# Moving VectorE's residual additions and its tables by tile and slot in a kernel of four conditional layers

**Profile.** One profiled execution on the slowest core, in us unless ns is written; L12 is line 12 of the kernel. 1 busy time (PEld: TensorE's weight loads), 2 busy tenths in 40 slices (PEclk: granted clock), 3 DMA queues, 4 the chain that ended last, 5 costly groups with the idle time before them and its releaser, 6 DMA issues.

```text
span 77.9 us, 2086 instructions
## 1 busy us (share of the span) xinstructions
PE 67.8 (87%) x480; PEld 57.8 (74%) x480; DVE 49.8 (64%) x182; ACT 44.7 (57%) x150; POOL 45.1 (58%) x143
## 2 busy tenths in 40 slices
PE   4999997999689999999999999999999999994000
PEld 4975595878579999999999998976245999993000
DVE  3968988662931254666666775666698067897920
ACT  0343599748429465767677664333737498887500
POOL 5991657065059267777777784444492056779770
PEclk9999999999999999999999999999999999999955
DMA  0590599976831454463233340000000000012132
GB/s 1 148 204 15 161 313 287 292 173 203 268 102 55 147 207 129 105 189 120 96 124 140 123 147 4 4 0 0 0 0 0 8 0 0 0 34 59 32 78 67
DMA packets 7924, 7.86 MB, mean 101 GB/s; under 512 B 1991, under 2 KB 5033, under 8 KB 7913
## 3 DMA queue, kind: packets, MB, share of 16 engines
q1 hardware_dynamic: 7156, 7.38, 32.5%
q10 hardware_dynamic: 660, 0.16, 1.1%
q0 software_dynamic: 96, 0.20, 0.8%
HBM read 7.21 MB, written 0.52 MB: 99 GB/s over the span
## 4 chain that ended last, share of the span: by engine, by line
PE 40%; DVE 25%; POOL 13%; issue 10%; ACT 4%; DVEq 3%; POOLq 3%
PE bank L560 10%; PE bank L573 9%; PE bank L610 3%; POOL rstd L1204 3%; DVE xrT L962 3%; POOLq L327 2%; POOL vpe L1203 2%; DVE w_diag L860 2%; DVE st L967 2%; DVE y_b L1052 2%; DVE mv L968 2%; DVE z L1041 2%; PE bank L615 2%; PE bank L570 2%; PE bank L616 2%
## 5 line engine op out<-in xcount | busy, mean ns | idle before, releaser
L730 ACT ACTIVATE hT<-bank,vecT 128x128 f32<-128x128 f32 x56 | 16.0, 368 | 11.5 <-PE bank L560 11.4
L560 PE MATMUL bank<-xs,wi_st 128*128 128x128 f32 x112 | 14.9, 278 | 0.4 <-POOL xs L1185 0.4
L573 PE MATMUL bank<-wo,hT 128*128 x112 | 15.0, 277 | 0.0
L560 PEld LDWEIGHTS bank<-xs,wi_st 128*128 128x128 f32 x112 | 13.5, 192 | 0.7 <-issue 0.6
L573 PEld LDWEIGHTS bank<-wo,hT 128*128 128x128 f32 x112 | 13.7, 192 | 0.0
L975 DVE TENSOR_SCALAR z<-bank,mv,rstd 128x128 f32<-128x128 f32 x14 | 5.7, 410 | 8.9 <-POOL rstd L1204 6.0
L1185 POOL COPY xs<-x1T 128x32 f32 x54 | 8.9, 208 | 3.4 <-ACT x1T L721 3.0
L763 ACT ACTIVATE h<-bank,vecT 128x512 f32<-128x512 f32 (+1 forms) x13 | 7.5, 589 | 5.0 <-PE bank L610 3.3
L1203 POOL TENSOR_SCALAR vpe<-mv 128x1 f32<-128x1 f32 x14 | 3.1, 221 | 10.6 <-DVE mv L968 10.5
L1204 POOL TENSOR_TENSOR rstd<-vpe,mhalf 128x1 f32<-128x1 f32 x14 | 7.9, 566 | 1.2
L452 PE MATMUL bank<-busy 128*128 128x128 f32 x42 | 7.4, 337 | 1.1 <-DVE busy L822 1.1
(11 more groups left out here) (192 smaller groups left out, 138.5 us busy)
## 6 DMA issues: line engine op xcount, KB each, us to landing
wi_st<-in_L_cond_Wi SPq DMA_DIRECT2D x14, 256.0 KB, 2.8
x_tok<-in_x SPq DMA_DIRECT2D x2, 256.0 KB, 4.2
out_x<-y SPq DMA_DIRECT2D x15, 16.0 KB, 1.4
w<-in_L_cond_w_sr SPq DMA_DIRECT2D x1, 128.0 KB, 3.6
w2s<-in_L_cond_w_sr SPq DMA_DIRECT2D x1, 128.0 KB, 3.0
out_x<-y ACTq DMA_DIRECT2D x5, 16.0 KB, 1.6
ew<-in_L_cond_expert_W ACTq DMA_DIRECT2D x1, 64.0 KB, 3.3
up_rows<-in_L_cond_up_W SPq DMA_DIRECT2D x1, 64.0 KB, 3.8
```

The lines of the kernel that those rows point to most:

```text
L560: last = T.matmul(up_chunk(w, c), wi_st[:, w % 3, c * P:(c + 1) * P], xs[:, w % NXS, :], start=True, stop=True)
L573: last = T.matmul(o, hT[:, w % 2, c * P:(c + 1) * P], wo[:, bass.ds(e, 1), c, :], start=False, stop=(c == NC1 - 1))
L730: last = V.activation(hT[:, w % 2, c * P:(c + 1) * P], up_chunk(w, c), ACT.Gelu, bias=vecT[:, bass.ds(e * NC1 + (R_BI + c), 1)])
```

**Timings so far.**

| what | before |
|---|---|
| time, median of 3 runs | 79.76 us |
| the profiled execution: its own time | 79.84 us |
| the profiled execution: span of the core | 77.9 us |
| mean granted TensorE clock | 0.975 |
| busy: PE, DVE, ACT, POOL | 67.8, 49.8, 44.7, 45.1 us |
| span's chain of waits: PE, DVE, POOL, issue | 40%, 25%, 13%, 10% |

**Computes.**

```python
x = _L0_cond_ref(x, itok_B_0_15, ...)     # adapter with one of 16 experts, residual, layer norm
x = _L1_cond_ref(x, itok_B_0_7, ...)
x = _L2_cond_ref(x, itok_B_0_2, ...)      # one of three small networks, residual, layer norm
x = _L3_cond_ref(x, condB_theta, condB_phi)   # rotation of feature pairs by two angles per sequence

def _L1_cond_ref(input_tensor, expert_idx, Wi, bi, Wo, bo, gamma, beta):
    h = gelu(einsum('bsh,bhi->bsi', input_tensor, Wi[expert_idx]) + bi[expert_idx][:, None, :])   # I = 512
    o = einsum('bsi,bih->bsh', h, Wo[expert_idx]) + bo[expert_idx][:, None, :]
    r = o + input_tensor
    y = (r - mean(r)) * rsqrt(var(r) + 1e-12)
    return y * gamma[expert_idx][:, None, :] + beta[expert_idx][:, None, :]
```

**Modification.** In the loop over the runs, the residual of run w+1 is added in iteration w, after the scatter and the reads of the blocks and ahead of normalize(w-1); before, the residual of run w stood first in iteration w. Three of the four operations on the tables move from the end of layer 0 to the point where VectorE waits for the experts' indices at the start. The fourth (`spread_o`) moves behind the residual of run 0.

```diff
@@ -833,6 +833,11 @@
             V.tensor_scalar(pick[R_0:, :, :, 0:NK], dom[R_0:].rearrange("e n (g k) -> e n g k", k=NK), row_dom[R_0:, 0:1], None,
                             ALU.is_equal).then_inc(pick_ready, 1)
 
+            dve.wait_ge(ident_ready, 1)
+            V.tensor_reduce(of_tile[:, :], ident[0:B, 0:B].rearrange("b (t r) -> b t r", r=BT), AX.X, ALU.add)
+            then(V.tensor_reduce(of_slot[:, :], ident[0:B, 0:B].rearrange("b (t r) -> b r t", r=BT), AX.X, ALU.add))
+            V.tensor_copy(to_rows[:, :, :], of_slot[:, :, None].to_broadcast([B, BT, S])).then_inc(spread_consts, 1)
+
             dve.wait_ge(ld_exp, 16)
             dve.wait_ge(consts, 1)
             then(V.tensor_copy(exp_f[:, :], exp_i[:, :]))
@@ -930,15 +935,6 @@
             rest = range(BT // 2, BT)
             cols = window_columns(ENG.DVE, 0, rest)
             blocks = window_blocks(ENG.DVE, 0)
-            dve.wait_ge(ident_ready, 1)
-            V.tensor_reduce(of_tile[:, :], ident[0:B, 0:B].rearrange("b (t r) -> b t r", r=BT), AX.X, ALU.add)
-            then(V.tensor_reduce(of_slot[:, :], ident[0:B, 0:B].rearrange("b (t r) -> b r t", r=BT), AX.X, ALU.add))
-            V.tensor_copy(to_rows[:, :, :], of_slot[:, :, None].to_broadcast([B, BT, S])).then_inc(spread_consts, 1)
-            dve.wait_ge(tile_consts, 1)
-            dve.wait_ge(order_c_ready, 1)
-            V.scalar_tensor_tensor(spread_o[:, :], tile_less_rank[:, :], order_c[:, 0:1], of_tile[:, :], ALU.add, ALU.mult
-                                   ).then_inc(spread_o_ready, 1)
-
             dve.wait_ge(rstd_ready, 2)
             for t in GROUPS_0[1]:
                 last = V.tensor_scalar(z0[:, t, :], tile0(t), rstd[:, t:t + 1], None, ALU.mult)
@@ -995,8 +991,13 @@
             for j, c in zip(rest, cols):
                 last = V.tensor_copy(xs[:, 0, j * S:(j + 1) * S], x1T[:, bass.ds(c, S)])
             last.then_inc(xs0_ready, 1)
+            residual(0, blocks[0][0])
+            dve.wait_ge(tile_consts, 1)
+            dve.wait_ge(order_c_ready, 1)
+            V.scalar_tensor_tensor(spread_o[:, :], tile_less_rank[:, :], order_c[:, 0:1], of_tile[:, :], ALU.add, ALU.mult
+                                   ).then_inc(spread_o_ready, 1)
+
             for w in range(NW):
-                residual(w, blocks[w][0])
                 if w >= 1:
                     norm_stats(w - 1)
                 if w >= LAG:
@@ -1007,6 +1008,8 @@
                     dve.wait_ge(trig_ready, 1)
                     V.tensor_scalar(token_i[:, :], bank[1][:, 3 * P:3 * P + NT], lane[:, 0:1], None, ALU.add
                                     ).then_inc(token_ready, 1)
+                if w + 1 < NW:
+                    residual(w + 1, blocks[w + 1][0])
                 if w >= 1:
                     normalize(w - 1)
```

**After the run.** New time over old: 0.9742, so faster.

| what | before | after |
|---|---|---|
| time, median | 79.66 us (79.43 to 79.78, 4 runs) | 77.59 us (77.34 to 77.79, 4 runs) |
| ratio after to before, 95% interval | | 0.9742 (0.97 to 0.9785) |
| the profiled execution: time, span | 79.84, 77.9 us | 77.34, 75.4 us |
| busy in the span: PE, DVE, ACT, POOL | 67.8, 49.8, 44.7, 45.1 us | 65.9, 49.7, 44.7, 45.0 us |

The kernel is 2.07 us faster, within the range forecast. The profiled executions lie 2.5 us apart, since the one before was slower than its median and the one after faster. VectorE, ScalarE and GpSimd are busy as long as they were: no work went away, only waits.

What follows compares the result with a forecast made beforehand. TensorE was taken to bound the runs up to about 36 us, the longer VectorE and GpSimd loop later, and TensorE throughout after the change. 79.76 - 1.1 - 0.3 - 0.6 + 0.1 = 77.9 us, range 77.3 to 78.8.

Steps and rivals of the forecast that it cites:

- The pace: In the late runs, TensorE would again set the pace at 2.01 us a run, saving 1.1 us of 13.14 us.
- The early runs: Up to about 36 us, TensorE was said to set the pace at 2.01 us a run; the sum has no term here.
- The step that was wrong in its reason: Late VectorE and GpSimd loop: nothing needs the residual so early; moving it shortens the loop by 0.2 to 0.3 us.
- The last runs: At the end of the runs, where TensorE also waits for z, another 0.3 us would be saved.
- The front: At the end of layer 0, four small table operations stand ahead of z; moving them brings z forward 0.6 us.
- The early wait: Three table operations go into a 0.5 us VectorE wait near the start; a cost of 0.1 us was charged.
- the strongest way to a slower kernel: Block reads ahead of the residual make z late in odd runs, tables delay the early chain: near 80.2 us; slower 0.04.

**Why the prediction was right, and which steps of it were off.**

The main cause: in the kernel before, the addition of the residual lay on a loop through VectorE and GpSimd whose turn (z, residual, statistics, root, z) took about 2.15 us, longer than TensorE's 2.01 us of work for a run. One run ahead and inside GpSimd's root, it lengthens no loop, and TensorE sets the pace. With the residual moved alone the kernel took 78.03 us, ratio 0.9814 (0.9749 to 0.9879), about 1.5 of the 2.07 us. The rest is the four operations on the tables, which stood ahead of z at the end of layer 0: with them moved alone it took 79.24 us, ratio 0.9934 (0.9899 to 0.9969), about 0.5 us.

Point by point:

- The pace. The forecast was that six late runs, 13.14 us, would fall to TensorE's 2.01 us each and save 1.1 us. The trace has 12.03 us, 1.11 us less. Not all of it is the loop: six turns of 2.15 us are 12.9 us, and one turn took 2.42 us for another reason (below), some 0.27 of the 1.11 us. All 13 steps from the first up projection to the last saved 1.20 us; the last 0.1 us comes from the runs before 36 us.
- The early runs. "TensorE sets the pace" until 36 us was true of TensorE alone. In the kernel before, VectorE's z stood 2.10 to 2.12 us apart, while TensorE's up projections stood 2.01 us apart:

```profile
28.10 0.41 DVE L975 TENSOR_SCALAR z<-bank,mv,rstd 128x128 f32<-128x128 f32 x1 [1.11 <-POOL rstd L1204]
...
30.22 0.41 DVE L975 TENSOR_SCALAR z<-bank,mv,rstd 128x128 f32<-128x128 f32 x1 [0.98 <-POOL rstd L1204]
...
32.32 0.41 DVE L975 TENSOR_SCALAR z<-bank,mv,rstd 128x128 f32<-128x128 f32 x1 [0.56 <-POOL rstd L1204]
```

  The statistics began 0.03 us after the down projection's end in the first run, 0.29 us after it in the next and 0.51 in the third: VectorE fell behind from the start, and TensorE lost nothing until that lead was used up, at about 34 us.
- The step that was wrong in its reason: the residual lay on the loop "although nothing of its run needs it so early". Once TensorE's lead was used up, it needed the residual almost at once. In the kernel before, xrT ended at 39.25 us and its transpose began 0.06 us later:

```profile
39.31 0.33 PE L570 MATMUL bank<-ident,xrT 128*128 128x128 f32 x1
```

  With the residual kept in its iteration but put behind the statistics, off the VectorE and GpSimd loop, the kernel got slower, 80.23 us (ratio 1.0059): a second loop of 2.15 us, from the statistics over the residual and TensorE's down projection to the next statistics, took over. With the residual a whole run ahead but still between z and the statistics, the time stayed at 79.71 us (ratio 1.0003), by the first loop. Both had to be cut. The change does so because it adds the residual a run ahead, and that this mattered was not in the forecast: here it was lucky, as its reasoning would have promised the same gain for the order that took 80.23 us. A run ahead and right behind the statistics cuts both loops too and took 78.07 us.
- The last runs, where TensorE waits for z: 0.3 us was estimated, 0.46 us came between the last up projection and the last transpose back. In the kernel before, the last transpose stood idle 0.20 us for z; in the kernel after it did not wait. That VectorE no longer carries its lag into the end fits this, but was not tried apart.
- The front: 0.6 us was forecast for z. With the tables alone z is 0.59 us and the first up projection 0.57 us earlier. In the profiled execution after, the latter is 0.75 us earlier, but 0.18 us of that was there by 10 us and is not of the change (below).
- The early wait: 0.1 us was charged, 0.03 was paid. The three operations lasted from 4.31 to 4.85 us; the cast that they precede began at 4.78 us in both kernels, and the operation behind it at 5.07 instead of 5.04 us.
- The block reads ahead of the residual in every second run were the strongest way to a slower kernel. They do move the residual and fill the idle time before z (xrT at 38.78, z at 39.21 us with no idle time), but the root had ended only at 39.11 us. z began 0.10 us behind it, as it did in the next turn, which has no block reads (root to 41.08, z at 41.18 us), so z was not late, and the up projections stayed 2.01 us apart.

The sum came out at 1.9 us against 2.07 us measured. By the two traces the last runs were undersized by some 0.15 us and the runs before 36 us, put at nothing, gave 0.1 us; the early wait was charged some 0.07 us too much. These traces are 2.48 us apart and the medians 2.07, so hundredths of a stage are not to be carried over to the medians.

In the kernel before, one of the six late runs took 2.42 us instead of 2.15: z began 0.47 us after the root had ended (47.10 to 47.57 us) with nothing in the profile that held it. With the tables alone moved the same z has the same gap (root to 46.54, z at 47.02 us), and with the residual behind the statistics of its own iteration too (47.35 to 47.82). The four traces in which the residual is added a run ahead have no such gap at z. In one of them, the order whose time stayed at 79.71 us, VectorE stands idle in the same turn ahead of the scatter for 0.53 us (x2T at 47.47 us), where the other turns have 0.15: inside the time of the root, so z is not held up. What the gap is stays open; the 1.1 us includes it.

**What to carry to other kernels.**

Where a pipelined loop runs slower than its busiest engine's work, follow one turn from an instruction to its own next instance through all engines, and count every operation that an engine does in between only because of its program order. Before moving such an operation, look at who reads its result and how soon: moved later it may close a second loop of the same length, moved one iteration ahead into another engine's latency it closed none here. Do not trust matmul busy time to tell whether TensorE sets the pace; compare the spacing of the same matmul in two stages.

**What the runs showed of the hardware.**

- A wait of TensorE for its operand may show nowhere as idle time. In the kernel after, the records of one run (two projections of 1.06 us, two transposes of 0.27) add up to 2.66 us, and the runs follow each other every 2.01 us: records overlap (an up projection's record lasts 1.06 us, the next record starts 0.89 us after it), so a start that comes up to 0.17 us late leaves no gap. TensorE's busy time was 13.03 of 13.14 us in a stretch that had 1.11 us of loss. Part of a wait also shows as a longer record: the transpose of xrT (128x128) has 0.27 us in the kernel after and 0.33 us where it started within 0.1 us of xrT's end.
- VectorE's three copies into `w_diag` (32x256, fp32) varied with GpSimd's work, in a part that the change does not touch. In the kernel before, the chain of waits has them as

```profile
8.59 0.37 DVE w_diag L860
8.97 0.78 DVE w_diag L860
9.77 0.38 DVE w_diag L860
```

and GpSimd's 128x512 addition ran from 8.75 for 0.78 us. In the kernel after it ran from 8.28 for 0.69 us, and the three copies take 0.57, 0.38 and 0.38 us. That is the 0.18 us at the front. GpSimd's start follows ScalarE's copy of the loaded input, which came at another time in each execution. All seven traces show the same: the longest of the three copies ends 0.22 or 0.23 us after GpSimd's addition, whether that ends at 8.79 us (a copy of 0.42 us, the three together 1.20) or at 10.36 (a copy of 0.70 us, together 1.50). Where the addition starts after the first copy has begun, it takes 0.78 to 0.91 us itself instead of 0.69. The Trainium skill, SBUF — State Buffer, section SBUF: two separate sides, says that VectorE, in a mode that uses two ports, and GpSimd take a shared pair of ports as an exclusive lock, so that the loser waits for the whole instruction. The traces agree with such a wait: the lengthened copy ends by GpSimd's end and not by its own start. No run here took either of the two away.
